# Last attention of a four-layer model: score matmuls over 32 partitions, with keys spread fourfold by VectorE

## The chip, the cores and the metric

The kernel runs on one core of a Trainium2 chip. The metric is the device time of one execution in microseconds (us); of several runs the median is given. A core has five engines that run side by side, each in its own order: TensorE (PE; its weight loads are listed as PEld), VectorE (DVE), ScalarE (ACT), GpSimd (POOL) and SyncE (SP). They are ordered against one another by semaphores alone. SBUF holds the tiles, PSUM has eight banks into which TensorE writes.

## What is computed

Four layers, each an attention of 128 tokens to 77 context rows and then a mixture of experts, for 8 batches, all in float32. The change lies in the attention of the last layer (16 heads of 8 columns, model width 128):

```python
q = split_heads(query, Wq, Lq)
k = split_heads(key, Wk, Lk)
v = split_heads(value, Wv, Lk)
scores = jnp.einsum('bhqd,bhkd->bhqk', q, k) / jnp.sqrt(jnp.float32(D_HEAD))
...
attn = jax.nn.softmax(scores, axis=-1)
ctx = jnp.einsum('bhqk,bhkd->bhqd', attn, v)
ctx = ctx.transpose(0, 2, 1, 3).reshape(B, Lq, D)
return ctx @ Wo.T
```

The scores are masked (causal, and by valid keys) before the softmax.

## The kernel before

Layers 0, 1 and 3 share one attention planner, the class `Attention`; `n` is the layer, `b` the batch, `j` the parity of the batch (double buffers). `rounds` (line 643) makes every engine run through the same list of slots, once for each step; step s works on batch s, finishes batch s-1 and projects batch s+1. Steps 0, 1 and 6 to 8 are written out, steps 2 to 5 are two turns of a hardware loop with two steps each.

The 16 heads are four groups `g` of four heads, and a step has four ticks, one for each group. The slots of the last layer, in order, are: S0, N3, F0 (projection of q and k of the next batch), T2 of the batch before, X0, A1 of the batch before; S1, N0, T3, X1, A2; S2, N1, T0, X2, A3; S3, N2, F1 (projection of v), T1, X3, A0, Y of the batch before. The kinds are:

- S, scores: TensorE multiplies q by the keys of four heads into bank 0 (line 747, 308 columns). VectorE adds the mask (863), inverts the sums of the group before (845), takes the largest (869) and divides the group before by its sums (849, `divide`, written to `pr`).
- X, exponentials with sums on ScalarE (949), four of 77 columns.
- T, transposes of `pr` on TensorE (752), copied to `pT` by ScalarE (962).
- A, values: TensorE multiplies 77 keys by 32 columns for each head (764); ScalarE copies to `oT` (971).
- Y, output projection (708): four pairs of full matmuls; VectorE adds to the tokens (898).
- F0 and F1: projections (691, 692 and 688), copied out by ScalarE (940, 943 and 932).

The heads have only 8 columns, so the scores of four heads are one matmul over all 128 partitions: the right operand holds, for each head, the keys multiplied by a mask that is 1 on that head's 8 partitions and 0 elsewhere. `headmask` (128 x 16) is that mask. ScalarE copies k from the bank to `k3` (943), and GpSimd writes all 16 masked copies to `kM`, 128 x 1232 elements, once for each batch (1010). TensorE waits for them with `k_spread` before the first scores of a batch (740). ScalarE waits for the `k_spread` of the batch before, ahead of writing `k3` (942).

The bank of F0 is free for its next use once the copy of k is done (`taken`). In the loop VectorE also copies the context rows of the next batch to `cb` (816) at F0. After its last expert, VectorE norms the tokens for the next attention (`xn`, 524) and only then enters the attention's slots.

Around step 7 and later (from about 640 us) VectorE runs the norms for the last mixture of experts between the ticks (`between_vector`).

Of the kernel before, what the change touches and what calls it, by code (L numbers as in the profile page):

```python
# [8 lines left out]
ALU = mybir.AluOpType  # L9
ACT = mybir.ActivationFunctionType  # L10
AX_X = mybir.AxisListType.X
# [33 lines left out]
def positive(value):  # L45

    return not isinstance(value, int) or value > 0
# [84 lines left out]
def build(nc, A, out):  # L132
    ctx = ExitStack()
    with ctx:
        def sb(name, shape, dt=F32):
            return ctx.enter_context(nc.sbuf_tensor(name, shape, dt))
# [3 lines left out]
        def sem(name):  # L140
            if name not in sems:
                sems[name] = ctx.enter_context(nc.semaphore(name))
            return sems[name]
# [50 lines left out]
        va = [sb(f"va{j}", [K, H * 64]) for j in range(2)]  # L194
        va8 = [sb(f"va8{j}", [K, H, 32]) for j in range(2)]
        cb = [sb(f"cb{j}", [D, K]) for j in range(2)]
        k3 = sb("k3", [128, K])
        rope = [sb(f"rope{j}", [128, 2, 4, S]) for j in range(2)]
        sc = sb("sc", [S, NG, G, K])
        pr = sb("pr", [S, NG, G, K])  # L200
# [148 lines left out]
        def read(eng, use):  # L349

            eng.wait_ge(filled[use[0]], use[1] + 1)
            return P[use[0]]

        def after(eng, use):

            eng.wait_ge(taken[use[0]], use[1] + 1)
# [6 lines left out]
        def loaded(eng, group):  # L363
            eng.wait_ge(sem("ld_" + group), loads[group])
# [306 lines left out]
        def mha_tensor(pe, n):  # L671
# [45 lines left out]
            def work(kind, g, b, j):  # L717
                if kind not in "XN":
                    first = 0
                    if isinstance(b, int) and b == B - 1:  # L720

                        if kind == "A" and g == NG - 1:
                            after(pe, m.use("A", NG - 2, b))
                            out_projection(fill(pe, m.use("Z" if n == 1 else "Y", 0, b)), j, 0, early)
                        if kind == ("Z" if n == 1 else "Y"):
                            first = early
                    use = m.use(kind, g, b)
                    bank = fill(pe, use)
                    if kind == "A" and g == 0:
                        projected(pe, b, True)  # L730
                    if kind == "S":
                        if g == 0:

                            projected(pe, b, False)
                            if n == 0:
                                pe.wait_ge(sem("roped"), 6 * b + 6)
                            elif n == 1:
                                pe.wait_ge(sem("k_low"), 2 * b + 2)
                            else:
                                pe.wait_ge(sem("k_spread"), b + 1)  # L740
                        if m.wide:
                            for i in range(2):
                                h = G * g + 2 * i
                                last = nc.tensor.matmul(bank[:, 2 * i * K:2 * (i + 1) * K], qT[j][:, h // 2, :],  # L744
                                                        kM[j][:, h:h + 2, :], start=True, stop=True)
                        else:
                            last = nc.tensor.matmul(bank[:, 0:G * K], qT[j][:, 0, :], kM[j][:, G * g:G * g + G, :],  # L747
                                                    start=True, stop=True)
                    elif kind == "T":
                        pe.wait_ge(sem(f"weights{n}"), NG * b + (g + 1))  # L750
                        for i in range(G):
                            last = nc.tensor.transpose(bank[0:K, i * S:(i + 1) * S], pr[:, g, i, :], ident[:, :])  # L752
                    elif kind == "A" and m.wide:

                        after(pe, m.use("T", g, b))
                        for i in range(G):
                            h = G * g + i
                            p_ = slice(64 * (i % 2), 64 * (i % 2) + 64)
                            last = nc.tensor.matmul(bank[p_, i // 2 * S:(i // 2 + 1) * S], va[j][:, h * 64:(h + 1) * 64],  # L759
                                                    pT[g][:, i, :], start=True, stop=True)  # L760
                    elif kind == "A":
                        after(pe, m.use("T", g, b))
                        for i in range(G):
                            last = nc.tensor.matmul(bank[32 * i:32 * i + 32, 0:S], va8[j][:, G * g + i, :], pT[g][:, i, :],
                                                    start=True, stop=True)
                    elif kind == "Z":
                        after(pe, m.use("A", NG - 1, b))
                        last = out_projection(bank, j, first, 8)
                    elif n == 1:

                        last = nc.tensor.matmul(bank[:, 0:D], zT[:, :], w["L1o2"][:, :], start=True, stop=True)
                    else:
                        if n == 0:
                            loaded(pe, "wo0")
                        after(pe, m.use("A", NG - 1, b))
                        last = out_projection(bank, j, first, parts)
                    last.then_inc(filled[use[0]], 1)
# [26 lines left out]
        def mha_vector(v, c, n):  # L804
            m = attn[n]

            def project(b, j, f):
                kind, part = m.fills[f]
                use = m.use("F", f, b)
                if f == 0 and not isinstance(b, int):  # L810

                    for k in m.PROJECTED:
                        v.wait_ge(filled[k], m.before(k, b - 1))
                    v.tensor_scalar(cb[j][:, :], one(cxT, b), 1.0, None, ALU.mult).then_inc(sem(f"cb{n}"), 1)
                if n == 0 and kind != "v":
                    is_k, is_swapped = kind[0] == "k", kind.endswith("s")
                    pair, width = 2 * part + is_k, K if is_k else S
                    if not is_swapped:  # L820

                        done = 6 * b + {0: -2, 1: 0, 2: 1, 3: 3}[pair]
                        if positive(done):
                            v.wait_ge(sem("roped"), done)
                    bank = read(v, use)
                    table = (sin if is_swapped else cos)[:, 0:width].unsqueeze(1).to_broadcast([128, 4, width])
                    v.tensor_tensor(rope[pair % 2][:, int(is_swapped), :, 0:width],
                                    bank[:, 0:4 * width].rearrange("p (n t) -> p n t", n=4), table, ALU.mult)\
                     .then_inc(taken[use[0]], 1)
                if n == 1 and kind == "k":  # L830

                    bank = read(v, use)
                    for e, done in ((0, sem("k_low")), (1, taken[use[0]])):
                        p_ = slice(64 * e, 64 * e + 64)
                        v.tensor_copy(kM[j][p_, 8 * part + e:8 * part + 8:2, :],
                                      bank[p_, 0:4 * K].rearrange("p (n t) -> p n t", n=4)).then_inc(done, 1)
# [83 lines left out]
        def mha_scalar(a, n):  # L920
            m = attn[n]

            def project(b, j, f):
# [14 lines left out]
                if kind == "qk":  # L938
                    bank = read(a, use)
                    nc.scalar.activation(qT[j][:, 0, :], bank[:, 0:S], ACT.Identity, scale=m.scale).then_inc(sem("q_taken"), 1)  # L940
                    if positive(b):
                        a.wait_ge(sem("k_spread"), b)
                    nc.scalar.activation(k3[:, :], bank[:, S:S + K], ACT.Copy).then_inc(taken[use[0]], 1)

            def work(kind, g, b, j):
                if kind == "X" and n == 3:
# [35 lines left out]
        def mha_pool(g_, n):  # L982
            m = attn[n]

            def project(b, j, f):
                kind, part = m.fills[f]
                use = m.use("F", f, b)
                if n == 0 and kind.endswith("s"):
# [12 lines left out]
                    else:  # L1001
                        for e in range(2):
                            p_ = slice(64 * e, 64 * e + 64)
                            if e:
                                g_.wait_ge(sem("roped"), done + 1)
                            g_.tensor_tensor(kM[j][p_, 8 * part + e:8 * part + 8:2, :], r[p_, 0, :, 0:K], r[p_, 1, :, 0:K], ALU.add)\
                              .then_inc(sem("roped"), 1)
                if kind == "qk":
                    after(g_, use)
                    g_.tensor_tensor(kM[j][:, :, :], k3[:, :].unsqueeze(1).to_broadcast([128, H, K]),  # L1010
                                     headmask[:, :].unsqueeze(2).to_broadcast([128, H, K]), ALU.mult)\
                      .then_inc(sem("k_spread"), 1)

            if n != 1:
                rounds(g_, m, project, lambda *slot: None)
                g_.wait_ge(sem("roped") if n == 0 else sem("k_spread"), 6 * B if n == 0 else B)

# [289 lines left out]
        def ffn_vector(v, c, n):  # L1309
# [75 lines left out]
            def biases():  # L1385
# [10 lines left out]
                    v.tensor_scalar(c2[:, :, :], cxT[:, :, :], wsim[:, 1:2], None, ALU.mult).then_inc(sem("c3"), 1)  # L1396
                if n == 2:

                    loaded(v, "w3")
                    c(v.tensor_scalar(bias3[:, :, :], validI[:, :, :], 0, NEG, ALU.is_equal, ALU.mult))  # L1400
                    c(v.tensor_tensor(bias3[:, :, :], bias3[:, :, :], causal[:, :].unsqueeze(1).to_broadcast([S, B, K]), ALU.min))
# [397 lines left out]
```

## Time and profile before

| what | us |
|---|---|
| median of 3 runs (lowest, highest) | 805.48 (801.77, 806.63) |
| the profiled execution | 800.22 |
| its span, first to last instruction | 798.5 |
| the rest of it, around the span | 1.7 |
| last attention, first exponentials of step 0 to those of step 7 | 572.49 to 641.92 |

The profile is of one execution; its page gives shares over the whole span: TensorE 82% busy, VectorE 52%, ScalarE 38%, GpSimd 21%. TensorE's granted clock has two levels here, shown as 1.00 (2.4 GHz) and 0.50 (1.2 GHz); its mean over the span is 0.879. In the lists of groups, each line is an instruction form with its line in the kernel, engine, output and inputs, shapes and count.

### The profile page before, as it was taken

The numbers are of one execution on the slowest core, as the hardware profiler recorded it, in microseconds if no ns is written. First come the engines' busy times: TensorE is split into PE (matmuls) and PEld (weight loads), VectorE is DVE, ScalarE is ACT, GpSimd is POOL, SyncE is SP. The second block draws the span as 40 slices with busy tenths as digits, with TensorE's granted clock in tenths as the row PEclk, the third lists the DMA queues.
The fourth block names the chain that finished last, engine by engine and source line by source line (L and its number), as shares of the span: only waits on it lengthen the run. The fifth ranks groups of instructions, "written<-read, shape, count | busy, mean of one in ns | idle before, by whom it ended". The sixth has DMA issues, their size and how long they took to land.

```text
span 798.5 us, 14065 instructions
## 1 busy us (share of the span) xinstructions
PE 651.0 (82%) x4639; PEld 552.8 (69%) x4639; DVE 414.7 (52%) x1310; ACT 300.2 (38%) x818; POOL 166.9 (21%) x211
## 2 busy tenths in 40 slices
PE   5999999789799998789978899999677784055455
PEld 5788888679678876679867799999454554045445
DVE  4878777746666758743364612123567785001111
ACT  1333334420345544334311244434498860032222
POOL 5433433100300002222030321210222235001111
PEclk9999999999999999879985699999799975577656
DMA  7400000031493000001400000110000001132210
GB/s 249 125 1 2 1 0 1 1 112 34 113 241 87 1 0 1 1 15 40 152 14 1 0 29 28 51 40 1 1 2 0 1 1 46 49 92 65 67 51 13
DMA packets 34680, 34.43 MB, mean 43 GB/s; under 512 B 9280, under 2 KB 27964, under 8 KB 34629
## 3 DMA queue, kind: packets, MB, share of 16 engines
q1 hardware_dynamic: 32293, 30.10, 13.9%
q10 hardware_dynamic: 1472, 2.10, 0.9%
q0 software_dynamic: 864, 1.59, 0.6%
q8 instruction: 28, 0.46, 0.2%
q14 instruction: 23, 0.19, 0.1%
HBM read 23.61 MB, written 10.63 MB: 43 GB/s over the span
## 4 chain that ended last, share of the span: by engine, by line
PE 67%; DVE 14%; ACT 6%; DMA 4%; issue 4%; SPq 2%; POOL 1%; DVEq 0%; POOLq 0%; ACTq 0%
PE bank L1219 13%; PE bank L697 9%; PE bank L708 5%; PE bank L744 4%; PE bank L759 4%; PE bank L752 4%; DMA rope<-sent 4%; PE bank L688 3%; PE bank L1199 3%; PE bank L1511 3%; PE bank L1200 3%; ACT pr L949 3%; PE bank L1201 3%; PE bank L1521 3%; DVE xn L524 2%
## 5 line engine op out<-in xcount | busy, mean ns | idle before, releaser
L1219 PEld LDWEIGHTS bank<-we,hT 128*128 128x128 f32 x1024 | 120.2, 193 | 3.1 <-DMA we<-in_L_experts 0.7
L1219 PE MATMUL bank<-we,hT 128*128 128x128 f32 x1024 | 120.6, 276 | 0.5 <-DMA we<-in_L_experts 0.5
L1377 DVE SCALAR_TENSOR_TENSOR x<-bank,r_cb,x 128x128 f32<-128x128 f32 x192 | 54.0, 344 | 116.8 <-PE bank L1219 116.6
L517 POOL TENSOR_TENSOR rstd<-ve,exponent 128x1 f32<-128x1 f32 (+1 forms) x56 | 34.7, 619 | 294.9 <-DVE ve L507 294.9
L1286 ACT ACTIVATE hT<-bank,we 128x512 f32<-128x512 f32 x96 | 64.6, 689 | 80.1 <-PE bank L1201 80.1
L962 ACT ACTIVATE pT<-bank 77x512 f32<-77x512 f32 x96 | 56.5, 589 | 77.7 <-PE bank L752 77.4
L752 PE MATMUL bank<-ident,pr 128*77 128x128 f32 x384 | 60.8, 283 | 15.3 <-DVE pr L849 15.2
L752 PEld LDWEIGHTS bank<-ident,pr 128*77 128x77 f32 x384 | 46.8, 153 | 31.3 <-issue 20.6
L1503 PE MATMUL bank<-ident,rope 128*128 128x128 f32 x15 | 6.5, 435 | 68.0 <-DMA rope<-sent 68.0
L744 PE MATMUL bank<-kM,qT 128*128 128x154 f32 x256 | 49.7, 317 | 7.8 <-DVE sc L881 6.7
L849 DVE TENSOR_TENSOR pr<-pr,rc 128x308 f32<-128x308 f32 x96 | 53.0, 552 | 0.1
L1503 PEld LDWEIGHTS bank<-ident,rope 128*128 128x128 f32 x15 | 2.7, 183 | 70.8 <-issue 70.8
L744 PEld LDWEIGHTS bank<-kM,qT 128*128 128x128 f32 x256 | 37.4, 196 | 14.6 <-DVE sc L881 8.3
L1580 DVE TENSOR_TENSOR rope<-bank,L0qs 128x128 f32<-128x128 f32 x15 | 4.4, 292 | 82.2 <-PE bank L1521 82.2
L949 ACT ACTIVATE pr<-sc,mx 128x77 f32<-128x77 f32 x128 | 44.2, 349 | 3.5 <-DVE mx L869 3.4
L619 ACT ACTIVATE xnT<-bank 128x512 f32<-128x512 f32 x16 | 9.5, 595 | 91.1 <-PE bank L611 91.1
L759 PE MATMUL bank<-pT,va 77*64 77x128 f32 x512 | 43.0, 290 | 0.0
L1199 PE MATMUL bank<-tokens_high,w_high 128*128 128x512 f32 x96 | 42.3, 441 | 0.0
L759 PEld LDWEIGHTS bank<-pT,va 77*64 77x64 f32 x512 | 27.2, 138 | 17.8 <-issue 8.6
L1200 PE MATMUL bank<-tokens_low,w_high 128*128 128x512 f32 x96 | 39.4, 411 | 0.0
L1201 PE MATMUL bank<-tokens_high,w_low 128*128 128x512 f32 x96 | 39.2, 408 | 0.0
L863 DVE TENSOR_TENSOR sc<-bank,bias 128x308 f32<-128x308 f32 x64 | 30.4, 475 | 15.7 <-PE bank L747 9.4
(249 smaller groups left out, 1334.0 us busy)
## 6 DMA issues: line engine op xcount, KB each, us to landing
sent<-far SPq DMA_DIRECT2D x1, 8385.0 KB, 38.6
we<-in_L_experts SPq DMA_DIRECT2D x16, 256.0 KB, 2.7
hT<-in_L_experts SPq DMA_DIRECT2D x15, 256.0 KB, 2.5
we<-in_L_experts SPq DMA_DIRECT2D x24, 128.0 KB, 2.1
wide_weights<-in_L_experts SPq DMA_DIRECT2D x1, 2048.0 KB, 7.9
rope<-sent SPq DMA_DIRECT2D x15, 129.0 KB, 2.1
wide_weights<-in_L_xattn_w_kv ACTq DMA_DIRECT2D x2, 512.0 KB, 6.1
x<-in_x SPq DMA_DIRECT2D x2, 256.0 KB, 3.2
```

Source lines behind the costliest of these rows:

```text
L697: last = nc.tensor.matmul(bank[:, i * width:(i + 1) * width], w[f"L{n}{kind}"][:, o:o + 128], rhs, start=True, stop=True)
L744: last = nc.tensor.matmul(bank[:, 2 * i * K:2 * (i + 1) * K], qT[j][:, h // 2, :], kM[j][:, h:h + 2, :], start=True, stop=True)
L752: last = nc.tensor.transpose(bank[0:K, i * S:(i + 1) * S], pr[:, g, i, :], ident[:, :])
L759: last = nc.tensor.matmul(bank[p_, i // 2 * S:(i // 2 + 1) * S], va[j][:, h * 64:(h + 1) * 64], pT[g][:, i, :], start=True, stop=True)
L949: last = nc.scalar.activation(pr[:, g, i, :], sc[:, g, i, :], ACT.Exp, bias=mx[:, g, i:i + 1], accum_out=total[:, g, i:i + 1])
L962: nc.scalar.activation(pT[g][:, :, :], bank[0:K, :].rearrange("p (h t) -> p h t", h=G), ACT.Copy)\
L1199: nc.tensor.matmul(bank[:, :], w1_high[j][:, block], tokens_high[:, half, :], start=True, stop=False)
L1200: nc.tensor.matmul(bank[:, :], w1_high[j][:, block], tokens_low[:, half, :], start=False, stop=False)
L1201: last = nc.tensor.matmul(bank[:, :], w1_low[j][:, block], tokens_high[:, half, :], start=False, stop=True)
L1219: last = nc.tensor.matmul(bank[:, t * D:(t + 1) * D], h[:, nb, t * S:(t + 1) * S], we[n][j][:, offset + nb * D:offset + (nb + 1) * D], sta ...
L1286: nc.scalar.activation(hT[q % 2][:, nb, :], bank[:, :], func, bias=we[n][j][:, at:at + 1])\
L1377: last = v.scalar_tensor_tensor(x[:, tile, :], bank[:, t * D:(t + 1) * D], s3["cb"][:, tile, bass.ds(2 * i + j, 1)], x[:, tile, :], ALU.mu ...
```

## The change

The keys are spread over the four heads of a group only. The score matmul of group `g` contracts over partitions 32g to 32g+31, where its four heads lie, so both operands are slices of 32 partitions. `k4` (128 x 4 x 77, double buffered) holds k four times, each time masked by a column of `quarter`; `quarter` (128 x 4) is the sum of `headmask` over the groups, made once by VectorE in the experts of layer 2. VectorE makes `k4` from the bank, at F0, after ScalarE's copy of q (`q_taken`), and then frees the bank. The copy of k to `k3`, the spread on GpSimd and the two waits for `k_spread` go; GpSimd has no slots in the last attention any more.

```diff
-        k3 = sb("k3", [128, K])
+        k4 = [sb(f"k4{j}", [128, G, K]) for j in range(2)]
+        quarter = sb("quarter", [128, G])
@@ mha_tensor, work, kind "S", g == 0
-                            else:
-                                pe.wait_ge(sem("k_spread"), b + 1)
@@ mha_tensor, work, kind "S"
-                            last = nc.tensor.matmul(bank[:, 0:G * K], qT[j][:, 0, :], kM[j][:, G * g:G * g + G, :],
+                            heads = slice(32 * g, 32 * g + 32)
+                            last = nc.tensor.matmul(bank[:, 0:G * K], qT[j][heads, 0, :], k4[j][heads, :, :],
                                                     start=True, stop=True)
@@ mha_vector, project
+                if kind == "qk":
+                    bank = read(v, use)
+                    v.wait_ge(sem("q_taken"), b + 1)
+                    v.tensor_tensor(k4[j][:, :, :], bank[:, S:S + K].unsqueeze(1).to_broadcast([128, G, K]),
+                                    quarter[:, :].unsqueeze(2).to_broadcast([128, G, K]), ALU.mult).then_inc(taken[use[0]], 1)
@@ mha_scalar, project, kind "qk"
-                    if positive(b):
-                        a.wait_ge(sem("k_spread"), b)
-                    nc.scalar.activation(k3[:, :], bank[:, S:S + K], ACT.Copy).then_inc(taken[use[0]], 1)
@@ mha_pool
-                if kind == "qk":
-                    after(g_, use)
-                    g_.tensor_tensor(kM[j][:, :, :], k3[:, :].unsqueeze(1).to_broadcast([128, H, K]),
-                                     headmask[:, :].unsqueeze(2).to_broadcast([128, H, K]), ALU.mult)\
-                      .then_inc(sem("k_spread"), 1)
-
-            if n != 1:
+
+            if n == 0:
                 rounds(g_, m, project, lambda *slot: None)
-                g_.wait_ge(sem("roped") if n == 0 else sem("k_spread"), 6 * B if n == 0 else B)
+                g_.wait_ge(sem("roped"), 6 * B)
@@ ffn_vector, biases, n == 2
+                    c(v.tensor_reduce(quarter[:, :], headmask[:, :].rearrange("p (g i) -> p i g", i=G), AX_X, ALU.add))
```

## Rows read from the trace of the kernel before

**Rows 1.** Groups by shape, 560 to 660 us: busy, mean ns; idle before, releaser.

```profile
L1010 POOL TENSOR_TENSOR kM<-k,headmask 128x1232 f32<-128x1232 f32 x8 | 18.8, 2346 | 50.7 <-ACT k L943 50.7
...
L943 ACT ACTIVATE k<-bank 128x77 f32<-128x77 f32 x8 | 1.8, 230 | 0.0
```

**Rows 2.** One line's instructions, `divide`: duration in ns, lowest, median and highest.

```profile
L849 DVE TENSOR_TENSOR pr<-pr,rc x32: 468/470/2492, 574.4 to 654.6; 128x308 f32<-128x308 f32 x32
```

**Rows 3.** Stretches: length; busy of PE, PEld, DVE, ACT, POOL; granted clock; DMA.

```profile
589.29:599.77 10.48, 7.83 (x72) 5.26 (x71) 7.86 (x19) 8.90 (x43) 2.26 (x1) 1.00 0.01 2
...
644.00:647.00 3.00, 1.89 (x18) 0.89 (x14) 2.83 (x13) 2.16 (x11) 1.21 (x3) 0.99 0.03 5
...
653.00:655.00 2.00, 0.72 (x9) 0.20 (x8) 1.83 (x9) 0.87 (x2) 1.10 (x2) 0.81 0.00 0
```

**Rows 4.** Timeline of step 3: start, length in us; idle before in brackets.

```profile
600.50 2.27 POOL L1010 TENSOR_TENSOR kM<-k,headmask 128x1232 f32<-128x1232 f32 x1 [8.30 <-ACT k L943]
600.61 2.49 DVE L849 TENSOR_TENSOR pr<-pr,rc 128x308 f32<-128x308 f32 x1
...
604.93 0.48 DVE L863 TENSOR_TENSOR sc<-bank,bias 128x308 f32<-128x308 f32 x1 [0.43 <-PE bank L747]
...
605.85 0.18 DVE L845 RECIPROCAL rc<-total 128x4 f32<-128x4 f32 x1 [0.44 <-ACT pr L949]
```

**Rows 5.** Waits of ScalarE, steps 2 to 5: total us, times, longest.

```profile
ACT pT L962 <- PE bank L752: 4.9, 4, 1.3
```

**Rows 6.** Timeline of VectorE: norms of either half ahead of the attention.

```profile
555.50 1.11 DVE L524 TENSOR_SCALAR xn<-x,mv,rstd 128x128 f32<-128x128 f32 x4 [1.23 <-POOL rstd L517]
...
565.37 3.04 DVE L524 TENSOR_SCALAR xn<-x,mv,rstd 128x128 f32<-128x128 f32 x4 [1.22 <-POOL rstd L517]
```

**Rows 7.** Timeline of ScalarE: first exponentials of step 0 and of step 7.

```profile
572.49 0.36 ACT L949 ACTIVATE pr<-sc,mx 128x77 f32<-128x77 f32 x1
...
641.92 0.36 ACT L949 ACTIVATE pr<-sc,mx 128x77 f32<-128x77 f32 x1 [0.34 <-DVE mx L869]
```

**Rows 8.** Timeline of TensorE, layer 2 projections; weights as rows*columns.

```profile
405.97 0.39 PE L1053 MATMUL bank<-sc,xnT 128*128 128x77 f32 x2
406.19 0.39 PE L1054 MATMUL bank<-sc,ones 128*128 128x77 f32 x2
406.51 0.48 PE L1035 MATMUL bank<-bqv,ones 1*128 1x128 f32 x2
406.92 0.49 PE L1036 MATMUL bank<-wqv,xnT 128*128 128x128 f32 x2
...
419.12 0.80 PE L1036 MATMUL bank<-wqv,xnT 128*128 128x128 f32 x2
419.84 0.79 PE L1035 MATMUL bank<-bqv,ones 1*128 1x128 f32 x2
```

**Rows 9.** Timeline of TensorE, and stretches of 1 us (columns as rows 3).

```profile
388.17 2.02 PE L1266 MATMUL bank<-b,combT 8*128 8x128 f32 x16 [0.33 <-ACT combT L1304]
...
389.00:390.00 1.00, 1.00 (x11) 1.00 (x9) 0.67 (x1) 0.00 (x0) 0.00 (x0) 1.00 0.87 180
...
391.00:392.00 1.00, 1.00 (x4) 0.81 (x3) 0.88 (x2) 0.69 (x1) 0.00 (x0) 0.50 1.03 395
...
538.00:539.00 1.00, 1.00 (x8) 0.84 (x8) 0.79 (x2) 0.00 (x0) 0.00 (x0) 1.00 0.00 0
```

**Rows 10.** Chain of waits at 1.2 GHz: start us, length us, what.

```profile
568.94 1.03 PE bank L747 x2
...
577.04 0.43 PE bank L688 x2
577.46 0.87 PE bank L752 x4
...
649.69 0.59 PE bank L764 x8
650.28 2.02 PE bank L708 x8
```

## The prediction

> **What bounds the kernel now.** I read the page first (shares of the engines, the chain that ended last), then the last attention alone, from 561 to 660 us, in six views: groups of instructions, one line's instructions, the waits of ScalarE, the timeline, the chain, and the granted clock by stretch. The page's 82% for TensorE is a mean over stages with different limits and says nothing about this one.
>
> In a loop step of the last attention the reader is to see that no engine is full: in 10.48 us TensorE is busy for 7.83, VectorE for 7.86, ScalarE for 8.90, GpSimd for 2.26, and the clock is 1.00, the 2.4 GHz level [rows 3]. The place to look for is where the work stands still, and there is one. GpSimd's spread begins at 600.50, VectorE's `divide` at 600.61, and that one takes 2.49 us [rows 4], where the median of the 32 is 470 ns [rows 2]. Both read two operands from SBUF, and the one that starts second waits for the other. TensorE's transposes then lack their weights, and ScalarE waits for those: 4 times, 4.9 us in all [rows 5], once in each of the four steps of the loop (2 to 5). In steps 1 and 6 `divide` happens to start first and nothing is lost. The same happens once more ahead of the stage: the last four `xn` of the norm take 3.04 us beside the first spread, and 1.11 us for the other half [rows 6].
>
> From the first exponential of step 0 to that of step 7 it is 641.92 - 572.49 = 69.4 us [rows 7], seven steps; less 4.9 that is 64.5, or 9.2 a step, which is about ScalarE's own 8.90 of work.
>
> **What the change takes away.** Eight spreads on GpSimd of 2.35 us and eight copies of k on ScalarE of 0.23 us [rows 1]. The spreads give back the waits: -4.9 us in the loop, and -1.9 us (3.04 - 1.11) at the start. The copies I count at nothing: in most steps ScalarE waits for TensorE's transposes right behind them. At most they give 8 x 0.23 = 1.8 us.
>
> **What it adds on VectorE.** Eight products of 128 x 308, one operand from PSUM. Nearest row: the bias add of the same shape, 0.48 us [rows 4]. It stands behind tick 0's `divide`, and its cover is VectorE's idle time in the next tick, 0.43 us for the scores and 0.44 us for the exponentials [rows 4]: 0.87 against 0.48, so nothing. Without the cover it would be 7 x 0.48 = 3.4 us. The new wait for `q_taken` has the next bias add queued behind it, and ScalarE's copy of q is done well before VectorE gets there; the score matmuls of the batch need `k4` only a step later. For batch 0 the spread follows `xn` and is covered by TensorE's transposes. The reduction that makes `quarter` lies in the layer 2 experts, where TensorE sets the pace: nothing.
>
> **What it changes on TensorE: the switch.** The score matmuls keep their 308 columns, so I leave their own price as it is. But they fill 32 rows, and everything around them 128 (or 77). The only rows of before that alternate so are the layer 2 projections, a matmul of 1 row and one of 128 by turns. Such a pair of passes starts 0.41 us after the last one (406.51 to 406.92), where two that both fill 128 rows stand 0.22 us apart (405.97 to 406.19): 0.19 us for a switch. At 1.2 GHz it is 0.72 (419.12 to 419.84) against 0.43: 0.29 us [rows 8, 10]. In a step the order is S1 T A S2 T A S3 F T A Y S0 F T A. A to S is a switch of tile already; new are the exits of four S and the entry from Y to S0, five in a step. Those behind S1 to S3 lie where the chain runs over ScalarE's exponentials and TensorE has time to spare. The two around S0 are on the path, since the transposes behind them release ScalarE: 0.38 a step, six times: +2.3; at the start, at 1.2 GHz, 2 x 0.29 = +0.6. Bounds: nothing, and all five, 7 x 0.95 = 6.7. I take the two on the path, 2.9 in all.
>
> No row has 32 rows of the array. The Trainium skill ("TensorEngine Tiling (Array Packing)", Tiling Modes, Key Properties) says that a change of tiling mode, not of tile, drains TensorE. By that rule 32 rows pay as 1 row does, and the sum up to here is -4.9 - 1.9 + 2.9 = -3.9 us; were it a matter of the single row, it would be -6.8.
>
> **What it changes on TensorE: the clock.** This decides. In the middle ticks of a step the score matmul is the only one that fills the array; transposes fill 128 x 77, the value matmuls 77 x 32. Full ones besides come only around the step's end (Y, F). What did TensorE do before its clock fell? At 388.17 it ran 16 matmuls of 8 rows on end; it was 1.00 busy from 389 to 390, and by 391 it stood at 0.50, that is 1.2 GHz [rows 9]. So a high busy share alone did not hold it; what stands out in that stretch is that its matmuls use 8 of 128 rows. Against it: behind the next such run, in layer 2, it stayed at 1.00 (538 to 539) [rows 9]; that one had full matmuls right up to it. And in this very attention, as soon as VectorE stretches the ticks, the clock falls to 0.50 after a stretch where TensorE is busy for 1.89 of 3.00 us, all of it with S, T and A [rows 3]. So the loop steps run with little to spare, and a score matmul on a quarter of the rows takes away most of what the middle of a step has. I expect 1.2 GHz there. It came back at about 653.8 [rows 3], behind eight full matmuls of Y, 2.02 us long [rows 10]; such a stretch comes once in a step, so I expect it back in some steps, for a part of the step.
>
> Price, from rows at that level [rows 10]: S 1.03, T 0.87, A 0.59, Y 2.02, a pair of projections 0.43. A step is 4 x (1.03 + 0.87 + 0.59) + 2.02 + 3 x 0.43 = 13.3, with five switches of 0.29 14.7 us: TensorE then sets the pace. At the upper level a step is (64.5 + 2.3) / 7 = 9.5. If the clock is low for three quarters of the time, a step is 1 / (0.75/14.7 + 0.25/9.5) = 12.9; half, 11.5; all, 14.7. I take three quarters, midway between half (low in the middle ticks alone) and all. Seven steps: 90.5, 80.8 or 102.9 against 69.4, so +21.1, +11.4 or +33.5. From tick 0 of step 7 on VectorE's norms set the pace, and I add nothing.
>
> **Sum.** +21.1, start -1.9 + 0.6: +19.8 us. On the profiled 800.2 that is 820. This execution lies 5.3 us under the median shown, 805.5, and under all three runs (801.8 to 806.6); a median is what will be compared, so 825.
>
> **Rivals.**
> 1. The clock holds. TensorE would be busier in shorter steps than the 7.83 of 10.48 at which it holds now; the fall at 391 speaks against it, the stay at 538 for it. Sum -3.9: 802. This is the case on the other side; what decides is whether the clock of the middle ticks stays at 1.00. The Trainium skill ("TensorE: Matmul & The Clock Gate", Part 1) has the clock set by how busy the engine has been lately, and by that rule it would hold; the trace has 1.00 busy just before a fall. Chance 0.14.
> 2. The clock holds and 32 rows switch for nothing: -6.8, 799. Chance 0.05. With the k copies too, and score matmuls shorter on 32 rows, more than 8 us could go: 0.04 of all for that.
> 3. The clock holds, and VectorE's product is a wait: bias add, largest, exponentials a tick later by 0.48, seven times +3.4, which eats up rival 1: 805. Idle time of 0.87 speaks against it. Chance 0.03.
> The forecast, 1.2 GHz for a good part of the steps, has the rest, 0.74.
>
> **How the numbers follow.** About 1%, 8 us, is what a measurement of this kernel can tell from no change. The forecast's own range is 805.5 + 10.1 to 805.5 + 32.2, that is 816 to 838; with the runs' scatter of some 2 us 814 to 840. It holds 0.74 at most, so the range reaches down to rival 1: 801 to 840. Slower 0.74 (the least of the forecast's cases is +10); rivals 1 and 3 and most of 2 lie within 1%: 0.22; faster 0.04.
>
> **What would show it.** `divide` at 0.47 us in all 32, and no wait of ScalarE for T after tick 0's exponentials: right on the stalls. `xn` before the stage at 1.1 us. A gap of 0.2 us behind each score matmul that was not there: right on the switch. Granted clock of 572 to 642: at 0.50 to 0.75 the forecast holds, at 1.00 it falls, and the time is near 802. Steps of 12 to 14 us with ScalarE waiting for TensorE: right on the pace; steps of 9.5: wrong. A wait of VectorE for `q_taken`, or of TensorE for the bank of k, would be a wait that I don't expect.

## The result, and the profile after

The changed kernel takes 825.13 us (median of four runs, 821.36 to 827.48) against 803.62 us for the kernel before (four runs, 801.64 to 806.63): a ratio of 1.026, 95% interval 1.020 to 1.032. It is slower by 21.5 us by the medians. Of the kernels below, q_masked_switch alone has slow runs, 823.25 and 823.84 us, over 1.5% above its fastest; its two others are given. The profiled execution took 824.49 us with a span of 822.8, 24.3 us more than the span of before, and its mean granted clock is 0.839 where it was 0.879.

What was to go is gone. The first fence is the one line of `divide` in all three attentions that use it (lowest, median, highest in ns), the second the timeline of VectorE with the norms of either half ahead of the last attention.

```profile
L854 DVE TENSOR_TENSOR pr<-pr,rc x96: 464/469/478, 28.7 to 677.7; 128x308 f32<-128x308 f32 x96
```

```profile
554.85 1.11 DVE L525 TENSOR_SCALAR xn<-x,mv,rstd 128x128 f32<-128x128 f32 x4 [1.23 <-POOL rstd L518]
564.72 1.11 DVE L525 TENSOR_SCALAR xn<-x,mv,rstd 128x128 f32<-128x128 f32 x4 [1.22 <-POOL rstd L518]
```

No division is above 478 ns (2492 in [rows 2]), and the second half of `xn` takes 1.11 us, as the first does (3.04 in [rows 6]). VectorE's new product is as cheap as its nearest row said; these are groups of instructions by shape, 560 to 690 us (busy, mean ns; idle before, releaser):

```profile
L833 DVE TENSOR_TENSOR k<-bank,quarter 128x308 f32<-128x308 f32 x8 | 3.8, 474 | 0.6 <-ACT qT L945 0.5
```

And yet the seven steps take longer. The first exponentials of step 0 and of step 7 in ScalarE's timeline, which answer to [rows 7]:

```profile
570.43 0.36 ACT L951 ACTIVATE pr<-sc,mx 128x77 f32<-128x77 f32 x1
...
664.38 0.35 ACT L951 ACTIVATE pr<-sc,mx 128x77 f32<-128x77 f32 x1
```

That is 93.95 us where it was 69.43: +24.5. Step 0 begins 2.06 us earlier (570.43 against 572.49; 0.65 of that was there before the first `xn`), and from the first exponential of step 7 to the end of the span it is 158.4 us where it was 156.6: +1.8. The three make 24.3, the whole difference of the spans. So the loss lies in these seven steps, and the stretches show its kind (length; busy time of TensorE, its weight loads, VectorE, ScalarE, GpSimd; granted clock):

```profile
572.00:585.00 13.00, 12.07 (x55) 6.92 (x54) 6.79 (x20) 9.46 (x45) 0.00 (x0) 0.50 0.01 2
585.00:600.00 15.00, 14.10 (x86) 8.07 (x84) 7.76 (x23) 11.44 (x56) 0.00 (x0) 0.73 0.01 2
600.00:615.00 15.00, 15.00 (x71) 8.89 (x70) 6.34 (x19) 8.89 (x43) 0.00 (x0) 0.50 0.00 0
615.00:630.00 15.00, 14.10 (x89) 8.92 (x89) 7.77 (x23) 11.34 (x55) 0.00 (x0) 0.73 0.00 0
630.00:645.00 15.00, 15.00 (x71) 8.72 (x70) 6.34 (x19) 8.85 (x43) 0.00 (x0) 0.50 0.01 1
...
570.43:664.38 93.95, 90.96 (x457) 53.37 (x457) 44.04 (x132) 61.82 (x290) 0.56 (x1) 0.57 0.00 1
```

In [rows 3] TensorE was busy for 7.83 of 10.48 us at 1.00, and ScalarE was the busiest. Now TensorE is busy nearly all the time (90.96 of 93.95 us), mostly at 0.50, the 1.2 GHz level, with two returns to 2.4 GHz; a mean of 0.57 over the seven steps means that it was at the lower level for 86% of them. ScalarE waits for it (total us, times, longest; from 570.43 to 664.38):

```profile
ACT pT L964 <- PE bank L752: 16.5, 23, 2.9
ACT qT L945 <- PE bank L693: 12.8, 6, 2.9
```

A whole step at the lower level, in the chain of waits (start us, length us, what; answers to [rows 10]). L747 is the score matmul, L692, L693 and L689 are projections, L752 the transposes, L764 the values, L709 the output projection:

```profile
631.10 1.32 PE bank L747 x2
632.42 0.73 PE bank L692 x2
633.14 0.34 PE bank L693 x2
633.48 0.85 PE bank L752 x4
634.34 0.59 PE bank L764 x8
634.92 1.32 PE bank L747 x2
636.24 1.07 PE bank L752 x4
...
642.19 0.64 PE bank L689 x2
...
644.27 2.01 PE bank L709 x8
646.28 1.32 PE bank L747 x2
```

From 631.10 to 646.28 it is 15.18 us, TensorE without a gap.

### The profile page after: what moved, and what is told of

Read it like the earlier page. It is cut to its first block, busy times and chain, and to the rows that moved or that the text cites. A ratio compares the mean times of both kernels' runs of the same rounds, so it can differ in the third digit from the quotient of the medians.

```text
span 822.8 us, 14052 instructions
## 1 busy us (share of the span) xinstructions
PE 694.5 (84%) x4639; PEld 573.4 (70%) x4639; DVE 408.7 (50%) x1319; ACT 300.8 (37%) x810; POOL 147.7 (18%) x203
## 4 chain that ended last, share of the span: by engine, by line
PE 74%; DVE 11%; DMA 4%; issue 3%; ACT 3%; SPq 2%; POOL 2%; POOLq 0%; DVEq 0%; ACTq 0%
PE bank L1216 13%; PE bank L698 9%; PE bank L752 6%; PE bank L709 6%; PE bank L743 4%; PE bank L747 4%; PE bank L759 4%; PE bank L689 3%; DMA rope<-sent 3%; PE bank L1509 3%; PE bank L1196 3%; PE bank L1197 3%; PE bank L1198 3%; PE bank L1519 3%; PE bank L764 2%
## 5 line engine op out<-in xcount | busy, mean ns | idle before, releaser
L1283 ACT ACTIVATE hT<-bank,we 128x512 f32<-128x512 f32 x96 | 64.5, 688 | 77.9 <-PE bank L1198 77.9
L752 PE MATMUL bank<-ident,pr 128*77 128x128 f32 x384 | 72.0, 319 | 7.3 <-DVE pr L854 7.3
L752 PEld LDWEIGHTS bank<-ident,pr 128*77 128x77 f32 x384 | 54.4, 176 | 29.4 <-issue 27.8
L1501 PEld LDWEIGHTS bank<-ident,rope 128*128 128x128 f32 x15 | 2.7, 180 | 69.4 <-issue 69.4
L854 DVE TENSOR_TENSOR pr<-pr,rc 128x308 f32<-128x308 f32 x96 | 45.0, 469 | 0.1
L747 PE MATMUL bank<-k,qT 32*128 32x308 f32 x64 | 40.5, 730 | 0.6 <-DVE sc L868 0.6
```

The lines of the kernel that those rows point to most:

```text
L747: last = nc.tensor.matmul(bank[:, 0:G * K], qT[j][heads, 0, :], k4[j][heads, :, :], start=True, stop=True)
L1283: nc.scalar.activation(hT[q % 2][:, nb, :], bank[:, :], func, bias=we[n][j][:, at:at + 1])\
```

## What the experiments tell apart

The changed kernel does three things at once: its score matmuls fill fewer rows, it puts switches of tile around them, and it moves work from GpSimd and ScalarE to VectorE. The theory on trial (A) is the prediction's: the rows cost the clock. The rivals: the switches do (B); the moved work does (C). Beside each median stands the ratio to the kernel before as it ran on the same chip; seven steps is the time between the first exponentials of step 0 and step 7 in the profile, that is in one execution, clock the granted one from 575 to 640 us. The runs went to three chips, on which the kernel before took 802.65 us (rows32, rows64, q_masked, q_masked_switch), 807.21 us (q_first72, q_first64, q_switch_ahead, after_full) and 804.34 us (q_full_ahead, spread_behind, q_split, q_vector); across them the ratios compare better than the times.

| kernel | us | ratio, 95% interval | seven steps | clock |
|---|---|---|---|---|
| before | 803.62 | 1 | 69.4 | 0.97 |
| after | 825.13 | 1.026 (1.020 to 1.032) | 93.9 | 0.61 |
| rows32 | 833.91 | 1.037 (1.031 to 1.042) | 98.8 | 0.50 |
| rows64 | 832.68 | 1.038 (1.032 to 1.044) | 95.0 | 0.50 |
| q_masked | 800.51 | 0.997 (0.994 to 1.000) | 69.4 | 0.93 |
| q_masked_switch | 809.47 and 817.18 | 1.009 and 1.018 (two runs) | 83.3 (of 817.18) | 0.81 |
| q_switch_ahead | 810.65 | 1.006 (1.003 to 1.010) | 77.9 | 0.85 |
| q_full_ahead | 803.42 | 1.000 (0.997 to 1.003) | 70.2 | 0.96 |
| q_first72 | 815.18 | 1.011 (1.007 to 1.015) | 86.7 | 0.63 |
| q_first64 | 829.45 | 1.030 (1.024 to 1.035) | 96.1 | 0.56 |
| after_full | 822.58 | 1.021 (1.017 to 1.025) | 94.9 | 0.55 |
| spread_behind | 796.80 | 0.991 (0.988 to 0.995) | 65.7 | 0.95 |
| q_split | 797.30 | 0.991 (0.988 to 0.994) | 65.8 | 0.96 |
| q_vector | 799.07 | 0.995 (0.992 to 0.998) | 69.3 | 0.97 |

### One part of the change alone: fewer rows in the kernel before

```diff
-    last = nc.tensor.matmul(bank[:, 0:G * K], qT[j][:, 0, :], kM[j][:, G * g:G * g + G, :],
+    heads = slice(32 * g, 32 * g + 32)      # rows64: slice(64 * (g // 2), 64 * (g // 2) + 64)
+    last = nc.tensor.matmul(bank[:, 0:G * K], qT[j][heads, 0, :], kM[j][heads, G * g:G * g + G, :],
```

> The kernel before with one edit: the score matmuls of the last attention are contracted over the 32 partitions of their four heads (the other 96 hold zeros in the keys); the spread of GpSimd, its wait and the copy of k stay. Theory A (the clock falls because the score matmuls fill 32 of 128 rows): granted clock 0.50 to 0.75 over the loop instead of 1.00, steps of 13 to 15 us, 822 to 832 us; GpSimd's collision with the divisions is still there. Theory B (the switches between 32 and 128 rows cost the clock, not the rows): the same here. Theory C (VectorE's product, or what went from GpSimd and ScalarE, did it): the clock stays at 1.00, only the switches are paid, 804 to 807 us.

> As rows32, but the contraction runs over 64 partitions, the 32 of the four heads and 32 more that hold zeros. Theory A: in between, since half of the rows are filled; the clock falls in part of the steps or not at all, 803 to 820 us and at least 5 us under rows32. Theory B: a switch is a switch, the time of rows32 within 3 us. Theory C: 804 to 807 us, as rows32.

The stretch of 575 to 640 us, of rows32 and then of rows64:

```profile
575.00:640.00 65.00, 63.57 (x285) 36.66 (x286) 26.93 (x82) 42.02 (x199) 10.32 (x5) 0.50 0.00 1
```

```profile
575.00:640.00 65.00, 63.95 (x295) 36.45 (x293) 26.98 (x81) 41.53 (x196) 9.34 (x5) 0.50 0.00 1
```

Theory C falls: GpSimd's spread and ScalarE's copy are still there, VectorE has no product, and the kernel is slower than the changed one. It lies a little above what A gave (822 to 832). But 64 rows are no better than 32: A had said at least 5 us, B within 3. By that this run speaks for the switches, which both kernels have. It is no strong word against the rows: both kernels stand at 0.50 for the whole stretch, the lower of the two levels, so that a difference in dose could not show in it.

### The other parts alone: rows kept at 128

q_masked keeps VectorE's fourfold product and contracts over all 128 partitions; then q has to be masked in place of k.

```diff
-    nc.scalar.activation(qT[j][:, 0, :], bank[:, 0:S], ACT.Identity, scale=m.scale).then_inc(sem("q_taken"), 1)
+    for g in range(G):
+        p_ = slice(32 * g, 32 * g + 32)
+        last = nc.scalar.activation(q4[j][p_, g, :], bank[p_, 0:S], ACT.Identity, scale=m.scale)
+    last.then_inc(sem("q_taken"), 1)
...
-    last = nc.tensor.matmul(bank[:, 0:G * K], qT[j][heads, 0, :], k4[j][heads, :, :],
+    last = nc.tensor.matmul(bank[:, 0:G * K], q4[j][:, g, :], k4[j][:, :, :],
```

> The changed kernel with its keys spread fourfold by VectorE, but the contraction runs over all 128 partitions again: ScalarE writes q in four copies of 32 partitions each into a tile of four blocks that was zeroed once, so that each block holds q of four heads and zeros elsewhere. No spread on GpSimd, no copy of k. Theories A and B: granted clock 1.00 in the loop, every division 0.47 us, the waits of 4.9 us and the 1.9 us ahead of the stage gone, ScalarE 0.4 us a step more (four copies for two), so 797 to 802 us. Theory C: the clock falls here too, over 815 us.

```profile
575.00:640.00 65.00, 53.30 (x436) 35.65 (x437) 40.96 (x121) 61.76 (x292) 0.00 (x0) 0.93 0.00 1
```

Within what was expected: no spread, no copy of k, the product on VectorE, and the clock mostly at its upper level. So the 25 us come with the score matmul's shape and not with the moved work. The stalls are gone, but the seven steps are as long as before (69.4), since ScalarE, with four copies of q, is now busy for 61.76 of 65 us.

To q_masked a small matmul is added, of 32 rows and 8 columns, behind each score matmul (two new switches around it) or ahead of it (one new switch, since A's tile stands ahead of it anyway); the control has 128 rows in the same place.

```diff
+    nc.tensor.matmul(P[7][:, 0:8], ones[0:32, :], upper[0:32, 0:8], start=True, stop=True)   # q_masked_switch: behind S; q_switch_ahead: ahead
+    nc.tensor.matmul(P[7][:, 0:8], ones[:, :], upper[:, 0:8], start=True, stop=True)         # q_full_ahead: ahead
```

> q_masked, and behind every score matmul one more of 32 rows and 8 columns, into a bank that nobody reads: as many switches to 32 rows and back as in the changed kernel or more, but no rows taken from the scores. Theory A: the clock stays at 1.00, and the switches cost what the prediction says, 2 to 5 us over q_masked (800 to 806 us). Theory B: the clock falls to 0.50 to 0.75, 815 to 830 us.

> q_masked with the small matmul of 32 rows and 8 columns ahead of each score matmul instead of behind it: then the way from A (a tile of 32 columns) to it is a switch that is there already, and the way out to the score matmul is the one new switch, as in the changed kernel. Theory A: 801 to 805 us at a clock of 1.00. Theory B: as q_masked_switch, 815 to 825 us. Theory D: less lost than with q_masked_switch's two switches a tick, 803 to 815 us.

> The control of q_switch_ahead: the small matmul ahead of each score matmul has 8 columns as there, but 128 rows, so the extra instruction is there and the switch is not. If the 10 us that q_switch_ahead lies over q_masked come from the switch: clock 1.00 as in q_masked, within 4 us of it, 798 to 804 us. If they come from the extra instruction: 807 to 813 us.

The stretch of 575 to 640 us, of q_masked_switch, q_switch_ahead and q_full_ahead:

```profile
575.00:640.00 65.00, 60.31 (x405) 38.95 (x404) 34.84 (x104) 52.43 (x244) 0.00 (x0) 0.81 0.00 1
```

```profile
575.00:640.00 65.00, 59.16 (x417) 40.85 (x417) 35.32 (x104) 55.16 (x260) 0.00 (x0) 0.85 0.00 1
```

```profile
575.00:640.00 65.00, 56.92 (x484) 40.05 (x484) 40.99 (x120) 61.00 (x290) 0.00 (x0) 0.96 0.00 1
```

Theory A alone falls here. The scores fill 128 rows, and still q_masked_switch has three steps of 12.4 to 13.5 us, in which the clock falls, and takes 809 and 817 us, where A had 800 to 806. The new switches of q_switch_ahead cost 7.7 us in the seven steps against its control (77.9 - 70.2), and some 5 us of the whole by the ratios (1.006 against 1.000). Of the 7.7 only some 2 are drain time: steps that keep the clock are 10.5 us in q_switch_ahead and 10.2 in the control. The rest, 5.5, lies in two steps that lose it, of 13.2 and 13.3; the control has no such step. So the switch takes from the clock too. After q_masked_switch a further theory was formed (D): few rows and switches both lower how much of the array works over a stretch of time, and the loop of before has little to spare.

### Rows without a switch, and both

Contracted over the first 72 partitions, a score matmul uses more than half of the rows and stays in the mode of its neighbours; over the first 64 it has nearly as many rows, and switches.

```diff
-    last = nc.tensor.matmul(bank[:, 0:G * K], q4[j][:, g, :], k4[j][:, :, :],
+    last = nc.tensor.matmul(bank[:, 0:G * K], q4[j][0:72, g, :], k4[j][0:72, :, :],     # q_first64: 0:64
```

> q_masked, but its score matmuls are contracted over the partitions 0 to 71 alone (heads of the other partitions are left out of the scores, so the output is not the reference's). More than 64 rows, so no switch of tile mode by what q_masked shows of T (128 rows) and A (77 rows) around it. Theory A (the unfilled rows alone bring the clock down): the loop drops to 0.50 in part, 808 to 825 us. Theory B (the switches bring it down): no gap behind the score matmuls, clock as in q_masked, 798 to 803 us. Theory D, formed after q_masked_switch (both take from the same thing, how much of the array works over a stretch of time: few rows lower it directly, switches by the time in which the array drains): something between, some steps at 0.50, 803 to 815 us.

> As q_first72 with the partitions 0 to 63: nearly the same filled rows, but now the switch of 0.2 to 0.3 us behind each score matmul. Theory A: as q_first72 plus 2 to 4 us for the switches. Theory B: 820 us or more while q_first72 stays near 800. Theory D: clearly lower in the clock than q_first72, 815 to 830 us.

The chain of waits at 1.2 GHz, L747 the score matmul, L710 the output projection, L690 and L693 projections, L752 the transposes; first of q_first72, then of q_first64:

```profile
626.39 1.33 PE bank L747 x2
627.72 0.85 PE bank L752 x4
...
630.48 0.43 PE bank L690 x2
...
632.35 2.01 PE bank L710 x8
634.35 1.03 PE bank L747 x2
```

```profile
624.79 1.32 PE bank L747 x2
626.12 0.72 PE bank L693 x2
...
628.62 1.32 PE bank L747 x2
629.94 1.06 PE bank L752 x4
```

With 72 rows the transposes behind the scores take 0.85 us, with 64 rows 1.06; the first score matmul of a step takes 1.03 behind the output projection, with 64 rows 1.32. So 72 rows pay no switch there, and this kernel shows the rows by themselves: seven steps of 86.7, 17.3 over q_masked, at a clock of 0.63. B, which had 798 to 803 us for it, falls; A had 808 to 825, which holds it, and D 803 to 815, which it misses by 0.2. That the heads left out change the data too was not looked at by itself. With the switch it is 96.1, 26.7 over q_masked and about the 93.9 of the changed kernel. For q_first64 A had 2 to 4 us over q_first72; it is 14.3 by the medians, and its 829.45 lies in D's 815 to 830. So rows and switches both take clock. What each is worth is less sure. In the profiled executions the rows alone are 17.3 and the switches alone 7.7, which nearly add up to the 26.7; by the ratios to the kernel before the rows are 1.4% (12 us), the switches alone 0.6% (5 us) and both 3.3% (27 us), and the 14.3 us from 72 to 64 rows, both on one chip, are nearly the switches alone. Which of the two weighs more is not settled. Of the theories D is left, but that both act through how much of the array works is its reading; that both act is what is shown.

### The rows given back as extra work

```diff
+    if kind == "S" and n == 3:    # behind each score matmul of the changed kernel
+        nc.tensor.matmul(P[7][:, 0:512 - G * K], ones[:, :], w["L3o"][:, 0:512 - G * K], start=True, stop=True)
```

> The changed kernel with more work for TensorE: behind each score matmul one matmul that fills 128 rows, with 204 columns, into a bank that nobody reads; the switches stay as they are. By its columns it is 0.35 us at 2.4 GHz, 1.4 us a step. Theories A and D: the array is filled as before the change, the clock is back at 1.00 for most of the loop, steps of 10 to 11.5 us, 802 to 814 us, so the kernel with more work is faster by 10 us or more than the changed one (825). Theory B: the switches are all there, the clock stays at 0.50 to 0.75, 830 to 845 us.

Three stretches:

```profile
575.00:620.00 45.00, 45.00 (x191) 29.05 (x189) 16.80 (x50) 23.31 (x109) 0.00 (x0) 0.50 0.00 1
620.00:632.00 12.00, 12.00 (x56) 6.98 (x58) 4.38 (x13) 6.67 (x32) 0.00 (x0) 0.50 0.00 1
...
634.00:660.00 26.00, 25.50 (x197) 16.48 (x196) 16.42 (x48) 21.48 (x102) 0.00 (x0) 1.00 0.00 0
```

Neither range held: 822.58 lies above A's and D's and below B's. The two halves say why. The stage begins at 0.50 as in every kernel here, and with the extra work it stays there for nearly four steps, of up to 18.2 us. Once up, between 632 and 634, the clock stays up for the last three steps, 10.2, 10.2 and 9.8 us, with every switch in place, where in the changed kernel both returns ended within about 7 us. So in this kernel the added full matmuls go with a clock that, once up, stays up in spite of the switches, but they don't bring it back sooner. With it the whole is a little faster than the changed kernel by the ratios (1.021 against 1.026), whose intervals overlap. What brings it back at one moment and not at another was not settled.

### The gain by itself, and what beats both kernels

```diff
     after(g_, use)
+    if positive(b - 1 if isinstance(b, int) else b):     # spread_behind: from batch 2 on
+        g_.wait_ge(sem(f"weights{n}"), NG * b - NG)
     g_.tensor_tensor(kM[j][:, :, :], k3[:, :].unsqueeze(1).to_broadcast([128, H, K]),
```

> The kernel before with one wait added: from batch 2 on the spread of GpSimd starts behind the division of tick 0 instead of beside it. This measures by itself the first term of the sum, the 4.9 us that the collision costs. If the term is right: all 32 divisions near 0.47 us, the four waits of ScalarE gone, step 9.2 to 9.6 us, 3 to 6 us under the kernel before, 797 to 801 us. If the stall only moves (to the next operation of VectorE that reads two operands from SBUF, or to a score matmul that waits for the spread): no gain, 802 to 806 us.

`divide` in the last attention (lowest, median, highest in ns) in spread_behind:

```profile
L849 DVE TENSOR_TENSOR pr<-pr,rc x32: 467/470/1067, 574.8 to 650.7; 128x308 f32<-128x308 f32 x32
```

One wait takes most of the collision away: no division of 2.5 us is left, the longest takes 1.07, the seven steps are 65.7 (3.8 less), and the kernel is at 0.991 of before. The term of 4.9 was real, a little smaller. The median is 7.5 us under that of before on the same chip, where 3 to 6 were expected; the 3.7 beyond the seven steps were not followed up.

q_split and q_vector move two, or all four, of q_masked's copies of q from ScalarE to VectorE.

```diff
-    for g in range(G):                    # ScalarE; q_vector: no copy left here
+    for g in range(2):
...
+    for g in range(2, G):                 # VectorE, ahead of its product; q_vector: range(G)
+        p_ = slice(32 * g, 32 * g + 32)
+        v.tensor_scalar(q4[j][p_, g, :], bank[p_, 0:S], m.scale, None, ALU.mult)
```

> q_masked with two of the four copies of q on VectorE: ScalarE was busy for 9.52 of the 9.94 us of a step there and loses 0.54, VectorE was busy for 6.39 and gains 0.4 to 0.5. If ScalarE paces the steps of q_masked: 9.4 us a step, some 3.5 us under q_masked, 795 to 799 us. If VectorE's longer tick 0 (product and two copies, 0.9 us against 0.87 us of idle time) is the wait: no gain, 799 to 802 us.

> q_masked with all four copies of q on VectorE: ScalarE at about 8.4 us a step, VectorE at about 7.3, in tick 0 1.3 us of product and copies against 0.87 us of idle time. If ScalarE's work paces: 793 to 798 us. If tick 0 of VectorE then paces, 0.4 us a step come back: 797 to 801 us. In both the clock stays at 1.00.

q_split does what was expected of it, with steps of 9.1 to 9.6 us. In q_vector tick 0 of VectorE is the wait, and its steps of 9.7 to 10.1 us are no shorter than q_masked's 9.94, where 0.4 us a step had been expected back, though the time lies in the range; waits of ScalarE, 575 to 640 us, in q_vector:

```profile
ACT pT L965 <- PE bank L752: 5.5, 9, 0.8
ACT pr L952 <- DVE mx L878: 4.0, 7, 0.8
```

spread_behind and q_split are both 0.9% faster than the kernel before, with intervals clear of 1, and some 28 us faster than the changed one. spread_behind needs one wait, and no change of layout.

## Why the prediction held, and where its steps missed

The forecast was 825.0 us, within 801 to 840; it is 825.1. That the loss is the clock's, and that TensorE then sets the pace, was right; that the time was met to a tenth is luck, as the steps show.

**The waits that go.** Shown: all divisions at 0.47 us, `xn` at 1.11 us. For the start -1.9 + 0.6 had been reckoned. The second half of `xn` ends 2.58 us earlier (565.83 against 568.41), 0.65 of it from ahead of `xn`, and from there to the first exponential it is 4.60 us where it was 4.08: -1.9 + 0.5. The 4.9 us of the loop are measured by spread_behind (3.8); in the changed kernel, where TensorE sets the pace, they can't be read off. In step 6 of before the spread has the earlier start by 0.02 us (632.19 against 632.21), not `divide`, and `divide` still takes 0.47: which of the two waits is not told by starts as close as that.

**Copies and product at nothing.** The product is as reckoned: 0.474 us each, and 0.6 us of idle time ahead of all eight. For the copies the reason given does not hold in general. In the changed kernel a copy less on ScalarE gives nothing because TensorE sets the pace; with the clock up ScalarE's copies are on the path, as the 3.6 us between q_masked and q_split show (69.4 against 65.8).

**The switch.** Comparing the changed kernel with q_first72 at 1.2 GHz, the entry from Y to S0 costs 0.29 (1.32 against 1.03), the exit to a projection 0.30 or 0.21 (0.73 and 0.64 against 0.43), the exit to the transposes 0.22 twice (1.07 against 0.85): five switches, 1.24 us a step, where 5 x 0.29 = 1.45 had been reckoned. At 2.4 GHz steps of q_switch_ahead and its control differ by 0.34 us, where 0.38 had been reckoned. The Trainium skill ("TensorEngine Tiling (Array Packing)", Key Properties) lays the drain to a change of mode and not of tile; the trace agrees on the mode, as the transposes behind 72 rows show none of it (0.85) and those behind 64 rows do (1.06).

**The step at 1.2 GHz: 15.18, not 14.7.** The mis-sized term is the score matmul. It was priced at 1.03 four times, from a row in which it follows full matmuls; behind the value matmuls it takes 1.33 without any new switch (q_first72), and that is three of the four. The prediction had named A to S as a switch that is there already, and left its price out of this sum: 3 x 0.30 = 0.9 too little, partly made good by the switches that were priced too high.

**The share of low time: 86%, not three quarters.** By the prediction's own formula, steps of 15.18 us for 86% of the time and of 9.5 for the rest make 98 us, and 93.95 were measured. Most of what is between them is step 0, which has no batch before it to finish and takes 10.86 us at 0.50 where a full step takes 15.18, 4.3 less; the prediction gave all seven steps the same price. So +24.5 in place of +21.1 comes of two terms that were too low and one that was too high. The returns came where they were expected: the clock rose at 592.1 and 619.4, at the end of the output projections that began at 590.61 and 617.41; behind the other four it did not rise. From step 7 on nothing had been added, as VectorE's norms had set the pace there; it is +1.8, with TensorE still at 0.50.

**The sum.** +19.8 had been reckoned, the profiled executions differ by 24.3 and the medians by 21.5. The time itself was met because the median of before, 805.5 then, is 803.6 with a fourth run, 1.9 us lower, which nearly cancels the 1.7 us by which the medians' difference was missed.

**The reason for the clock.** This is the step that missed in its kind: "a score matmul on a quarter of the rows takes away most of what the middle of a step has". The rows do take clock (17.3 us alone in the profiled executions), but the switches, which the prediction priced as drain time only, take clock as well (7.7 us alone, 5.5 of them clock). And one of the two falls that it was read from, the one behind the 16 matmuls of 8 rows [rows 9], does not come each time. In the changed kernel the same matmuls run, and the clock stays up:

```profile
389.00 2.02 PE L1263 MATMUL bank<-b,combT 8*128 8x128 f32 x16 [0.33 <-ACT combT L1301]
...
391.00:392.00 1.00, 1.00 (x6) 0.83 (x6) 0.95 (x2) 0.06 (x1) 0.00 (x0) 1.00 1.00 387
```

So that row could not carry the inference; q_first72 does. All three rivals wanted the clock to hold, and it didn't. By the rule of the Trainium skill ("TensorE: Matmul & The Clock Gate", Part 1), the clock set by how busy the engine has been, the changed kernel would have held it; the trace differs: TensorE was busy for 15.00 of 15.00 us at 0.50 (600 to 615 us), and in q_masked for 53.30 of 65 us at 0.93. The measurement decides.

## What to carry to other kernels

A shorter contraction doesn't make a matmul shorter when its columns stay, and where it leaves rows of the array empty and changes the tile it can cost the clock of everything around it: look, before the change, at how much else in that stretch fills the array, and whether the clock has already fallen nearby. A collision of two engines that only their order brings about can be undone by order: one wait gave 0.9% here, where the rewrite that removed the same collision lost 2.6%. And when operands have to be masked to keep the array full, share the copies between the engines by their idle time, since four on one of them took the whole gain.

## What was not expected of the hardware

- A TensorE that is busy nearly without a gap can stay at 1.2 GHz for tens of us: 63.57 of 65 us busy at 0.50 in rows32, 45.00 of 45.00 in after_full.
- A matmul of 72 rows stays in the mode of its neighbours, one of 64 does not: 0.85 against 1.06 us for the transposes behind it.
- Switches of tile cost clock as well as time: one small matmul of 32 rows a tick takes the mean clock from 0.96 (the same with 128 rows) to 0.85, and the seven steps from 70.2 to 77.9 us.
- With extra full matmuls a clock that was up stayed up (three steps of about 10 us), and one that was down was not lifted for two steps on end (18.2 us each).
